# Eleven unread products fewer at the start, three more in the second row: a transformer kernel on eight cores

### Which function is being tuned?

```python
x = x + 0.5 * moe(layernorm(x))        # 2 shared slots, 15 experts, top 3
x = x + retention(layernorm(x))        # 8 heads of 16, rotated queries and keys
x = x + 0.5 * moe(layernorm(x))
x = x + 0.5 * fp4_ffn(layernorm(x))
x = x + diff_attention(layernorm(x))
x = x + 0.5 * fp4_ffn(layernorm(x))
# moe: h = x @ fc1 + b;  a = gelu(h_gate) * h_up * mult;  y = sum over experts of comb * (a @ fc2)
# comb: softmax(x @ gate), top 3, renormalised
```

### What does the change do?

The first call of `pe_keep` makes 16 products instead of 27; a new call makes three, in bank 4, ahead of the turning of row 0's queries and keys.

```diff
         self.pe_first(pe)
-        self.pe_keep(pe, 7, 27)
+        self.pe_keep(pe, 7, 16)
         moe.pe_turn_x(pe, 0)
         self.pe_keep(pe, 7, 3)
         moe.pe_gate_up(pe, 0, 0)
...
         moe.pe_gate_up(pe, 1, 5)
         moe.pe_gate_up(pe, 1, 6)
         moe.pe_down(pe, 1, 2)
+        self.pe_keep(pe, 4, 3)
         ret.pe_turn_qk(pe, 0)
         moe.pe_gate_up(pe, 1, 7)
         moe.pe_gate_up(pe, 1, 8)
```

### Where does the old version spend its time?

One profiled execution on the slowest core, in us unless ns is written; L12 is line 12 of the kernel. 1 busy time (PEld: TensorE's weight loads), 2 busy tenths in 40 slices (PEclk: granted clock), 3 DMA queues, 4 the chain that ended last, 5 costly groups with the idle time before them and its releaser, 6 DMA issues.

```text
span 203.8 us, 3436 instructions; the slowest of 8 cores (199.9 to 203.8 us)
## 1 busy us (share of the span) xinstructions
PE 191.9 (94%) x1162; PEld 144.8 (71%) x1162; DVE 151.6 (74%) x433; ACT 101.9 (50%) x225; POOL 35.8 (18%) x38
## 2 busy tenths in 40 slices
PE   7999999997999889999999899998999999999984
PEld 2476888885878558877868798863558998665463
DVE  2166689555599798599797779798888699486990
ACT  3199658448413357953426856504434613355243
POOL 1325750012005411612610100001000200110000
PEclk9999999999699999999999999999999999999999
DMA  6899781058200000560000073000000000000001
GB/s 115 247 270 332 219 157 43 2 96 184 113 0 5 0 0 0 134 258 0 5 0 2 3 251 138 2 0 0 0 3 0 0 3 0 0 2 5 0 0 51
DMA packets 5734, 13.44 MB, mean 66 GB/s; under 512 B 635, under 2 KB 2645, under 8 KB 5717
## 3 DMA queue, kind: packets, MB, share of 16 engines
q1 hardware_dynamic: 5573, 13.12, 23.5%
q10 hardware_dynamic: 144, 0.11, 0.2%
HBM read 12.90 MB, written 0.32 MB: 65 GB/s over the span
## 4 chain that ended last, share of the span: by engine, by line
PE 53%; DVE 25%; issue 8%; ACT 8%; POOL 4%; DVEq 0%; ACTq 0%
PE bank L662 9%; PE bank L1689 6%; PE bank L1503 5%; PE bank L81 4%; PE bank L83 3%; PE bank L82 3%; DVE moe_act L637 3%; POOL ret_y_rstd L939 3%; PE bank L1307 3%; PE bank L1382 2%; PE bank L591 2%; DVE moe_gated L624 2%; PE bank L876 2%; PE bank L1316 2%; DVE diff_products L1549 2%
## 5 line engine op out<-in xcount | busy, mean ns | idle before, releaser
L611 ACT ACTIVATE moe_gelu<-bank,small 128x256 f32<-128x256 f32 x68 | 31.5, 476 | 24.3 <-PE bank L83 24.2
L81 PE MATMUL bank<-moe_xh,fc1h 128*128 128x256 f32 x126 | 40.9, 325 | 0.5 <-DVE moe_gated L624 0.2
L662 PE MATMUL bank<-moe_act,fc 128*128 128x256 f32 x136 | 36.7, 389 | 1.0 <-DVE moe_act L637 1.0
L82 PE MATMUL bank<-moe_xh,fc1l 128*128 128x256 f32 x126 | 35.8, 284 | 0.0
L83 PE MATMUL bank<-moe_xl,fc1h 128*128 128x256 f32 x126 | 35.7, 283 | 0.0
L624 DVE SCALAR_TENSOR_TENSOR moe_gated<-bank,small,moe_gelu 128x256 f32<-128x256 f32 x60 | 28.0, 478 | 7.5 <-ACT moe_gelu L611 7.0
L1689 PE MATMUL bank<-ones 128*128 128x512 bf16 x115 | 31.3, 409 | 1.1 <-DVE moe_chosen L435 1.1
L662 PEld LDWEIGHTS bank<-moe_act,fc 128*128 128x128 f32 x136 | 23.3, 189 | 8.1 <-DVE moe_act L637 2.8
L637 DVE SCALAR_TENSOR_TENSOR moe_act<-moe_weights,small,moe_gated 128x256 f32<-128x256 f32 x54 | 25.8, 496 | 3.5 <-issue 2.2
L81 PEld LDWEIGHTS bank<-moe_xh,fc1h 128*128 128x128 f32 x126 | 24.3, 193 | 3.7 <-issue 1.6
L82 PEld LDWEIGHTS bank<-moe_xh,fc1l 128*128 128x128 f32 x126 | 24.3, 193 | 0.8 <-issue 0.5
(11 more groups left out here) (249 smaller groups left out, 313.0 us busy)
## 6 DMA issues: line engine op xcount, KB each, us to landing
moe_weights<-spread_weights SPq DMA_DIRECT2D x10, 640.0 KB, 8.6
load_fc<-in_fc1T SPq DMA_DIRECT2D x3, 384.0 KB, 9.1
fc<-in_fc2T SPq DMA_DIRECT2D x3, 256.0 KB, 9.4
load_fc<-in_fc1T SPq DMA_DIRECT2D x2, 256.0 KB, 5.1
load_fc<-in_fc1T SPq DMA_DIRECT2D x1, 512.0 KB, 9.3
ret_rope<-in_rope SPq DMA_DIRECT2D x1, 512.0 KB, 7.9
moe_weights<-spread_weights SPq DMA_DIRECT2D x1, 512.0 KB, 8.0
ret_attn_w<-in_attnW SPq DMA_DIRECT2D x1, 384.0 KB, 8.9
```

The source lines that it names most:

```text
L81: pe.matmul(out, w_hi, x_hi, start=start, stop=False)
L82: pe.matmul(out, w_lo, x_hi, start=False, stop=False)
L611: act.activation(self.GS[:, g % self.GATES, :], self.gx_banks[g % 3][:, 0:CN], ACT.Gelu, bias=self.env.b1[:, i, 1:2]).then_inc(self.gelu_d ...
L662: pe.matmul(y, env.fc2[:, i * P:(i + 1) * P], self.A[:, g % self.ACTS, :], start=(i == 0), stop=(i == SLOTS - 1)).then_inc(self.y_step, 1)
```

### How long did it take before?

| what | value |
|---|---|
| time, median of 3 runs | 205.61 us (205.4 to 207.35) |
| profiled execution, its own time | 205.63 us |
| its span on the slowest core (core 0) | 203.8 us |
| spans of cores 0 to 7 | 203.8, 200.7, 203.1, 199.9, 203.7, 200.1, 200.6, 203.7 us |
| mean granted clock, cores 0, 4 and 7 | 0.992 |
| mean granted clock, the other cores | 1.000 |
| TensorE matmul busy | 191.9 us (94%), 1162 instructions |
| VectorE busy | 151.6 us (74%) |
| ScalarE busy | 101.9 us (50%) |
| GpSimd busy | 35.8 us (18%) |
| unread products (L1689) | 115, together 31.3 us busy |

### Did it help?

The kernel now needs 0.56% less time.

| what | before | after |
|---|---|---|
| median time | 205.61 us (204.15 to 223.04, 11 runs) | 204.21 us (203.5 to 204.91, 11 runs) |
| ratio of after to before | | 0.9944, 95% interval 0.9918 to 0.997 |
| profiled execution, span of the slowest core | 203.8 us (core 0) | 202.8 us (core 4) |
| mean span of the eight cores in it | 201.95 us | 200.30 us |
| cores with a granted clock under 0.994 in it | 0, 4 and 7 | 4 |

The account below looks back on a forecast made before the run. TensorE was taken to bound the kernel, busy for 191.9 of 203.8 us. The start's 1.7 us and the clock's 0.5 us summed to 2.2 us less: 203.4 us, 80% between 201.5 and 205.9 us.

Parts of the forecast that it names:

- Eleven products of 0.21 us are 2.3 us of the chain: At the start, the eleven unread products taken out are the fast ones, 0.21 us each, shortening TensorE's chain by 2.3 us.
- the tile is written at 6.23 us: At the start, row 0's normalised tile is written by about 6.23 us, before sixteen products end near 7.5 us.
- 1.5 to 2.0 us survive the first row: At row 0's first spread-weight multiply, already waiting 0.18 us for DMA, 1.5 to 2.0 us of the start's gain remain.
- the queue ahead of them does not move: In row 0, the queue ahead of the spread weights does not move with TensorE, giving back part of the 2.3 us.
- If the three products hold the clock, 3.4 us at half rate shrink by 1.7 us, on three cores: At the queries' and keys' turning, filling 0.77 us idle saves about 1.7 us on three cores; 0.5 us in the sum.
- The strongest way to the other side: the clock falls in the first row: After fewer start products, TensorE's clock rises later or falls after the turning; row 0 at half rate gives about 206.5 us.

### Why was the prediction right in direction and forecast twice the gain?

I forecast 203.4 us, 2.2 us (1.1%) less; measured was 204.21 us and a ratio of 0.9944 (0.9918 to 0.997), on a second chip 0.996 (0.9933 to 0.9988): 0.8 to 1.2 us of 205.6 us. Direction and range held. The outcome called the likeliest, over 1% faster (0.53), did not come; within 1% had been given 0.36. The sum was made on one core, and the time is that of the slowest of eight.

**Main cause.** The shorter start brings every core earlier to VectorE's first multiply with a spread weight of row 0. These are routing weights that a core writes to HBM (15 KB) and reads back for all partitions (nine experts, 1152 KB), and the read-back does not come earlier by as much: over the eight cores the write was issued 1.62 us earlier in the mean (18.07 to 16.45 us), the read only 0.58 us (22.57 to 21.99 us). How late it lands differs from core to core, and the latest, core 7, kept nothing of the start's gain at this multiply (30.57 to 30.85 us). With row 0 reading two experts' weights instead of nine, and the rest of the change as it is, the longest wait fell to 0.33 us, from 2.36 us with the whole change on the same chip. The slowest core took 201.62 us instead of 202.96 us, with 203.77 us before, and the ratio was 0.9897 (0.984 to 0.9954, 4 runs). So that landing is worth 1.3 us on the slowest core of the changed kernel.

Not all of the 1.3 us need be gain that the change lost: the kernel before waited for these weights too, and it was not run with the small read. An estimate from the profiled executions: a multiply without a wait follows the turning by 20.27 us, which gives 30.15 us at the latest before, where 30.75 us was measured, and 28.19 us after, where 30.85 us was measured. By it the landing took 0.6 us from the latest core before the change and 2.7 us after.

**"Eleven products of 0.21 us are 2.3 us of the chain."** True for the core that was read: 2.46 us on core 0. The mean over the eight was 1.63 us (9.16 to 7.53 us). The products came 0.43 us apart at first and at 0.21 us later, and the step from one to the other came between 4.0 and 7.05 us on the different cores: on core 4 at 4.0 us before the change and at 7.0 us after it, so that its turning moved by 0.90 us only. And "the tile is written at 6.23 us" held on few cores: its two instructions took 0.60 us on three of the eight cores before the change and 1.54 to 1.62 us on the other five. Where the tile is late and the step early, sixteen products are over before it is there: after the change TensorE waited 1.78 and 1.90 us for it on cores 2 and 3. The Trainium skill, "TensorE: Matmul & The Clock Gate", "Wait — 56ns, not 53.3ns?", gives 426.7 ns and 215.7 ns between products of 512 columns at the lower and the full clock; the 0.43 and 0.21 us of the trace agree.

**"1.5 to 2.0 us survive the first row."** In the profiled executions the first multiply with a spread weight moved by 1.51 us in the mean (30.22 to 28.71 us), within the estimate, but the latest one from 30.75 to 30.85 us, not at all (to 29.64 us in the profiled execution on the second chip). This is the step that failed: a wait of 0.18 us on one core was taken as the price for all, where the waits before were already up to 2.03 us. Without a wait the multiply follows the turning by 20.27 us (9.12 to 29.39 us before, 6.81 to 27.08 us after); that distance, taken from each core, would have shown it. Timelines of the kernel before, core 4 and core 3:

```profile
30.70 0.48 DVE L637 SCALAR_TENSOR_TENSOR moe_act<-moe_weights,small,moe_gated 128x256 f32<-128x256 f32 x1 [2.03 <-DMA moe_weights<-spread_weights]
```

```profile
29.39 0.48 DVE L637 SCALAR_TENSOR_TENSOR moe_act<-moe_weights,small,moe_gated 128x256 f32<-128x256 f32 x1
```

That "the queue ahead of them does not move" was right in kind: the 15 KB write to HBM that the read waits for was issued 2.46 us earlier on core 0 (18.76 to 16.30 us), the read 0.14 us later (22.32 to 22.46 us). With the read put ahead of 816 KB of other loads it was issued no earlier (22.18 instead of 22.23 us on core 1), so its issue waits for the write and not for those loads. The Trainium skill, "DMA: Bandwidth & Descriptors", "Two DMAs through the same engine are not ordered", says that within one queue of a DMA engine descriptors start in order. That the small write, behind the large loads, keeps the read waiting for 6.2 us, and for 3.6 us where it is issued later, agrees with it.

**"If the three products hold the clock, 3.4 us at half rate shrink by 1.7 us, on three cores."** After the change no profiled core has half clock at 50 to 56 us, and core 0 takes 22.14 us from this turning to that of row 2's tile, instead of 23.66 us: 1.52 us, near the 1.7. They do not hold it on every core: in a kernel with six more unread products in row 0, core 3 fell to half clock at 49 us, ahead of the three, after TensorE had idled for 1.20 us behind row 1's weights. A core that had no wait there pays: from the turning of row 0's expert output to that of row 2's tile it takes 32.1 us instead of 31.75 us. Alone the three products gave 1.0025 (0.9993 to 1.0057). In the profiled execution of the whole change the slowest core had its half clock in row 2 instead, from 89 to 92 us behind late weights, and lost 3.0 us there. The 0.5 us that the sum gave to this term is not shown by any run: alone the products gained nothing, and what they add to the short start is open (below).

**"The strongest way to the other side: the clock falls in the first row."** It did fall there, not after the turning, as written, but at 31 to 35 us, behind the longer wait for the spread weights. With the short start alone the mean core was 0.71 us shorter and the slowest only 0.14 us, the slowest had a low clock in 8 of 9 executions, and the ratio was 0.9986 (0.9948 to 1.0024). It is hardly the main cause: six unread products in that wait took the cores with a mean granted clock under 0.994 down from 16 of 88 to 6 of 80, and the time stayed where it was (0.9969 against 0.996); the slowest profiled core then waited 3.52 us for the weights, with its clock at 1.000 throughout. These products made the mean core 0.61 us longer, so their gain and their cost are not separated. Nor do the late weights of the later rows look like the main cause: with rows 1 to 3 reading a fifth of theirs the ratio was 0.9933 (0.9905 to 0.996) and the slowest core 1.19 us under before, where the small read in row 0 gave 2.15 us. The two were on different chips, and their ratios' intervals overlap.

**Open.** The two parts alone measured 0.9986 and 1.0025, the whole 0.9944 and 0.996. That the three products pay only where the short start has made TensorE wait more would fit the low clock on 26 of 72 cores with the short start alone and on 9 and 16 of 88 with the whole, but these were different chips, and the intervals of the short start alone (0.9948 to 1.0024) and of the whole (0.9918 to 0.997, 0.9933 to 0.9988) overlap; it is not shown. Why the weights land late on some cores and not on others was not tried either.

### What carries over to other kernels?

Where the time is that of the slowest of several cores, read the point that a change moves on every core, and the distance between two such points on a core that doesn't wait: a core that is later than this distance is held by something else, and a gain upstream ends there. Work that starts earlier than its data only moves the wait; find the transfer that ends it and how much it moves. Unread products in a wait can keep the clock up, but on cores without that wait they are plain delay, so they are worth trying only where nearly all cores wait.

### What did the runs show of the hardware?

- How long TensorE had been idle did not decide alone whether it fell to half clock: with the short start alone one core fell after an idle gap of 1.86 us that ended at 31.25 us, another kept 1.00 after a gap of 3.52 us that ended at 32.13 us.
- In the first microseconds the granted clock reads 1.00 while products follow each other at twice their later distance (0.43 against 0.21 us), so the distance has to be read there and not the clock column.
- From the issue of a write of 15 KB to HBM until the read behind it was issued it took from 3.2 us (18.73 to 21.91 us, core 6 before the change) to 8.4 us (16.36 to 24.71 us, core 1 with rows 1 to 3 reading a fifth of their weights). What sets it on a core was not tried.
- The two normalising instructions of row 0's tile take either 0.60 to 0.61 us or 1.53 to 1.70 us in the profiled executions, on different cores in each, before the change (0.60 us on cores 0, 3 and 4) as after it (0.60 us on cores 0, 1 and 4). What stretches them was not tried.
